# GpSimd in place of ScalarE for the first term of the mixed streams, tiles 0 to 11

**Trace summary.** One profiled execution on the slowest core, in us unless ns is written; L12 is line 12 of the kernel. 1 busy time (PEld: TensorE's weight loads), 2 busy tenths in 40 slices (PEclk: granted clock), 3 DMA queues, 4 the chain that ended last, 5 costly groups with the idle time before them and its releaser, 6 DMA issues.

```text
span 2289.4 us, 49436 instructions; the slowest of 8 cores (2278.1 to 2289.4 us)
## 1 busy us (share of the span) xinstructions
PE 2125.0 (93%) x17986; PEld 1311.4 (57%) x18272; DVE 1552.4 (68%) x3318; ACT 1130.1 (49%) x1568; POOL 195.7 (9%) x337
## 2 busy tenths in 40 slices
PE   4899999999999999999899999999999999998876
PEld 3788777777767766655554444445444544444433
DVE  5899787777777776544310018898489866898196
ACT  4888766666656655443242232366425743343341
POOL 2233211111111111110000000000000000000100
PEclk8999999999999999999999999999999999999987
DMA  9999799999999999999567768698877878678568
GB/s 255 319 318 322 128 119 119 121 123 121 122 119 120 121 120 124 126 127 112 176 194 220 219 212 265 197 300 261 266 239 213 293 260 267 219 229 285 173 239 324
DMA packets 177836, 462.81 MB, mean 202 GB/s; under 512 B 11616, under 2 KB 11904, under 8 KB 165504
## 3 DMA queue, kind: packets, MB, share of 16 engines
q0 software_dynamic: 58336, 163.86, 46.3%
q1 hardware_dynamic: 119264, 295.77, 40.5%
HBM read 489.22 MB, written 144.71 MB: 277 GB/s over the span
## 4 chain that ended last, share of the span: by engine, by line
PE 67%; DVE 17%; DMA 6%; issue 5%; ACT 3%; SPq 0%; DVEq 0%; ACTq 0%; POOLq 0%
PE psm L940 24%; PE psq L838 18%; PE pss L863 7%; PE pv L879 7%; DVE probs L1483 2%; PE pskv L824 2%; PE pskv L821 2%; PE psy L1059 2%; PE psT L803 1%; DVE Tb L1670 1%; DVE ub L1668 1%; PE psD L1043 1%; DVE Sm L1673 1%; DMA xt<-xk 1%; DVE vb L1675 1%
## 5 line engine op out<-in xcount | busy, mean ns | idle before, releaser
L940 PE MATMUL psm<-wsl,actT 128*128 128x512 bf16 x3984 | 911.2, 380 | 14.1 <-DMA wsl<-wbt_bf_d 5.1
L1483 DVE TENSOR_TENSOR probs<-pss,mask 128x1024 f32<-128x1024 f32 (+7 forms) x585 | 534.3, 939 | 186.8 <-PE pss L863 163.3
L940 PEld LDWEIGHTS psm<-wsl,actT 128*128 128x128 bf16 x4096 | 393.4, 98 | 456.3 <-issue 13.9
L1198 ACT ACTIVATE probsT<-probs 128x1024 bf16<-128x1024 f32 (+1 forms) x436 | 454.6, 1046 | 360.0 <-DVE probs L1483 355.0
L838 PE MATMUL psq<-lnT_own,wq_bf 128*128 128x512 bf16 x1878 | 473.3, 379 | 13.5 <-issue 3.5
L879 PEld LDWEIGHTS pv<-vt,probsT 128*128 128x128 bf16 x3446 | 229.3, 98 | 110.7 <-issue 26.2
L879 PE MATMUL pv<-vt,probsT 128*128 128x129 bf16 x3446 | 270.7, 221 | 16.5 <-DVE attn_out L1472 5.4
L1496 DVE TENSOR_TENSOR xs<-psm,xs 128x512 f32<-128x512 f32 x128 | 87.2, 686 | 287.3 <-PE psm L940 193.9
L1214 ACT ACTIVATE xb<-xs,nm 128x512 bf16<-128x512 f32 x128 | 92.1, 719 | 377.1 <-DVE xs L1496 368.5
L863 PE MATMUL pss<-q_bf,kfm 128*128 128x128 bf16 x3446 | 265.1, 219 | 14.2 <-ACT q_bf L1176 6.0
L838 PEld LDWEIGHTS psq<-lnT_own,wq_bf 128*128 128x128 bf16 x2048 | 183.7, 98 | 155.6 <-issue 8.4
(11 more groups left out here) (178 smaller groups left out, 1735.2 us busy)
## 6 DMA issues: line engine op xcount, KB each, us to landing
wsl<-wo_bf_d SPq DMA_DIRECT2D x64, 1024.0 KB, 8.2
wsl<-wbt_bf_d SPq DMA_DIRECT2D x64, 1024.0 KB, 8.6
xt<-xk SPq DMA_DIRECT2D x48, 1024.0 KB, 10.0
wq_bf<-wq POOLq DMA_DIRECT2D x128, 256.0 KB, 17.9
wo_bf_d<-wo POOLq DMA_DIRECT2D x32, 1024.0 KB, 21.1
wbt_bf_d<-wbt POOLq DMA_DIRECT2D x32, 1024.0 KB, 24.5
x_d<-xs SPq DMA_DIRECT2D x128, 256.0 KB, 9.2
xbuf<-x_d POOLq DMA_DIRECT2D x12, 2048.0 KB, 13.1
```

What stands on the lines that cost most here:

```text
L940: ins = pe.matmul(psm[t][:], actT[st % 2][:, f, 128 * t:128 * (t + 1)], wsl[k % 4][:, ff, :], start=(f == 0), stop=(f == NF - 1 and st < 2))
L1198: act.activation(probsT[:, n % 3, 0:w], probs[:, n % 2, 0:w], AF.Exp, scale=SLOPES[h]).then_inc(s_ex, 1)
L1483: ins = v.tensor_tensor(probs[:, n % 2, 128 * pos:128 * (pos + cnt)], pss[n % 2][:, 128 * pos:128 * (pos + cnt)], mask[:, 128 * b:128 * (b ...
```

**Starting point.**

- time of the kernel, median of 3 (range): 2293.53 us (2293.48 to 2297.05)
- profiled execution, span of its slowest core: 2289.4 us
- spans of the 8 cores: 2278.1 to 2289.4 us
- mean granted TensorE clock, both dies: 0.985
- TensorE matmul busy: 2125.0 us, 93%
- VectorE busy: 1552.4 us, 68%
- ScalarE busy: 1130.1 us, 49%
- GpSimd busy: 195.7 us, 9%
- first terms (48 on ScalarE, L1241): 56.6 us
- further terms (144 on VectorE, L1736): 175.1 us

**Computes.**

```python
x_norm = x * jax.lax.rsqrt(jnp.mean(x * x, axis=-1, keepdims=True) + RMS_EPS)
H_res = sinkhorn_log((x_norm @ W_res.T).reshape(B, T, n, n) + H_res_base)
H_pre = jax.nn.softmax(x_norm @ W_pre.T + H_pre_base, axis=-1)
H_post = jax.nn.softmax(x_norm @ W_post.T + H_post_base, axis=-1)
g = jax.nn.sigmoid(gate)[0]
H_res = (1.0 - g) * I + g * H_res
x_streams = x.reshape(B, T, n, C)
x_pre = jnp.einsum('btnc,btn->btc', x_streams, H_pre)
y = x_pre @ W_branch
x_mixed = jnp.einsum('btij,btjc->btic', H_res, x_streams)
return (x_mixed + jnp.einsum('btc,btn->btnc', y, H_post)).reshape(B, T, nC)
...
x = x + _L0_ffn_ref(_layernorm(x, axis=-1), ...)
```

**Patch.** The four instructions per tile that make the first terms move from ScalarE's program into GpSimd's, where they become `tensor_scalar` (multiply, add) with the same operands and the same semaphore `s_fi`. They stand between the tile loads and stores: the first terms of tile t+1 come ahead of the store of tile t in GpSimd's order. Two waits are written out that GpSimd's earlier loads also have (the store that frees the buffer, and the norm that reads it).

```diff
         load_in(0)
         load_in(1)
         for q in range(3):
+            first_terms(4 * q)
+            first_terms(4 * q + 1)
             store_out(4 * q)
             load_in(4 * q + 2)
+            first_terms(4 * q + 2)
             store_out(4 * q + 1)
             load_in(4 * q + 3)
+            first_terms(4 * q + 3)
             store_out(4 * q + 2)
             store_out(4 * q + 3)
...
+        def first_terms(t16):
+            q, u = t16 // 4, t16 % 4
+            g.wait_ge(d_xb[in_slot(t16)], 16 * loads_of_slot(t16))
+            g.wait_ge(s_hc, q + 1)
+            if t16 >= 1:
+                g.wait_ge(s_mx, 16 * (t16 - 1) + 12)
+            if t16 >= 3:
+                g.wait_ge(d_xo[out_slot(t16)], 16 * stores_of_slot(t16 - 3))
+            if 3 <= t16 <= 10:
+                g.wait_ge(s_na, 2 * (t16 - 2))
+            for i in range(4):
+                g.tensor_scalar(xbuf[:, out_slot(t16), 1024 * i:1024 * (i + 1)],
+                                xbuf[:, in_slot(t16), 1024 * i:1024 * (i + 1)],
+                                cf[:, u, 5 * i:5 * i + 1], bi[:, u, i:i + 1],
+                                ALU.mult, ALU.add).then_inc(s_fi, 1)
...
-        def first_terms(t16, due):
-            q, u = t16 // 4, t16 % 4
-            act.wait_ge(d_xb[in_slot(t16)], 16 * loads_of_slot(t16))
-            act.wait_ge(s_hc, q + 1)
-            if t16 >= 1:
-                act.wait_ge(s_mx, 16 * (t16 - 1) + 12)
-            for i in range(4):
-                if i:
-                    yield due + 1.3 * i
-                act.activation(xbuf[:, out_slot(t16), 1024 * i:1024 * (i + 1)],
-                               xbuf[:, in_slot(t16), 1024 * i:1024 * (i + 1)], AF.Identity,
-                               bias=bi[:, u, i:i + 1],
-                               scale=cf[:, u, 5 * i:5 * i + 1]).then_inc(s_fi, 1)
...
-                    due = (PLAN[(q, ("branch", u - 1))] if u else PLAN[(q, "coef")]) + 0.2
-                    yield due
-                    yield from first_terms(t16, due)
```

**Predicted.** TensorE, almost without a gap, was taken as the bound, so only its waits count: -7 (relief) + 12 (turns) + 2 (tiles 10 and 11) gave +7 us, shaded to +5: 2298.5 us, range 2285 to 2308.

**Effect.** New time over old: 1.0057, so slower.

The kernel with the change took 2305.57 us (median), the kernel before 2293.51 us: a ratio of 1.0057, 95% interval 1.0043 to 1.0072. It is slower by 0.57%, about 13 us. The ratio leaves out one of its six executions, in which one die ran at a lower granted clock (2454.4 us), so it is not quite the ratio of the medians. In the profiled execution the spans of the eight cores run from 2293.3 to 2303.2 us.

What follows compares the result with a forecast made beforehand.

Steps and rivals of the forecast that it cites:

- Slower, and by turns of the two engines: Tiles 0, 4 and 8: GpSimd's reads and VectorE's two-SBUF-operand instructions take turns, together about +12 us; slower given 0.44.
- How those 12 us come about: Tiles 0, 4 and 8: xp late by three GpSimd operations, 3.6 us, mix by a fourth; TensorE loses 3.6 to 4.8 us each.
- Relief in tiles 10 and 11, -7 us: TensorE's 3.40 and 3.12 us waits for late xbT mostly go, with some smaller waits: about -7 us.
- The load of tile 11 later by 2 us: Tile 9's store behind 4.8 us of first terms moves this load 2 us; with turns in tiles 10 and 11, some +2 us.
- The sum: Whole kernel: -7 + 12 + 2, or +7 us, shaded to +5 since VectorE may catch some up.
- The rival: Where GpSimd meets VectorE's sum, both read side by side; only the gain stays, time 2287 us; chance 35%.

**Why the prediction was right, and where it was not.**

The main cause of the loss is that GpSimd operations that read SBUF and VectorE instructions with two inputs in SBUF take turns, in the tiles where both start on the same event; TensorE, which waits for VectorE's sum there, then waited 3.19 us in place of 0.96 us and came back at its lower clock. Four extra GpSimd operations at the head of each of the three quarters, with every first term left on ScalarE, made the kernel slower by 0.51% (interval 0.34 to 0.67%); with four memsets in the same places, which read nothing, the difference was 0.11% (-0.03 to 0.26%). The whole change made it slower by 0.57% (0.43 to 0.72%). Two engines reading one tile is not what costs: in the kernel before, ScalarE read the same tile beside VectorE's sum, and the three accumulations took 4.06 us.

**Slower, and by turns of the two engines: right.** The forecast was that GpSimd and VectorE would take turns on `xbuf` in the first tile of each quarter, at 12 us for the three tiles. With only these three tiles' first terms on GpSimd the kernel was slower by 0.53% (0.34 to 0.72%), which is 12 us on 2293.5 us. The Trainium skill ("SBUF — State Buffer", section "Who interferes with whom") says that a VectorE instruction with two SBUF inputs contends with a GpSimd instruction that reads SBUF, not with one that only writes it. The runs here agree: three accumulations took 6.22 us beside reading operations and 4.06 us beside memsets.

**How those 12 us come about: half right.** The forecast made `xp` late by three GpSimd operations, 3.6 us, all of it TensorE's wait, and priced a tile at 3.6 to 4.8 us. In the trace `xp` came 2.24 us later (6.30 us for three accumulations against 4.06 us), and TensorE's wait grew from 0.96 to 3.19 us. The rest is a term that the forecast left out: after that wait TensorE was granted 0.52 of full speed, its 1.2 GHz level, and eight matmuls took 3.42 us in place of 1.89 us. 2.23 and 1.53 us make 3.8 us per tile. That this lies within the 3.6 to 4.8 us forecast is luck: the delay was over-priced by 1.4 us and the clock, put at nothing, made that up.

**Relief in tiles 10 and 11, -7 us: wrong.** ScalarE had held TensorE up there behind the tile load, for 3.40 us at tile 10 and 3.12 us at tile 11, and the forecast took most of both away. Once ScalarE was free, the next in line was the sum, which GpSimd now slowed, and at tile 11 the load itself came later. In the changed kernel:

```profile
2076.47 0.61 PE L1011 MATMUL psF<-ident,xp_bf 128*128 128x128 bf16 x8 [1.06 <-ACT xp_bf L1257]
...
2099.40 0.76 DVE L1714 TENSOR_SCALAR xp<-xbuf,hpp 128x1024 f32<-128x1024 f32 x1 [3.77 <-DMA xbuf<-x_d]
...
2104.11 0.61 PE L984 MATMUL psF<-ident,xb 128*128 128x128 bf16 x8 [1.79 <-ACT xb L1234]
...
2111.10 0.91 PE L1011 MATMUL psF<-ident,xp_bf 128*128 128x128 bf16 x8 [4.66 <-ACT xbT L1248]
```

In the kernel before tile 11 also had a short wait, besides the 3.12 us:

```profile
2097.09 0.61 PE L964 MATMUL psF<-ident,xb 128*128 128x128 bf16 x8 [0.33 <-ACT xb L1214]
```

Tile 10's wait shrank from 3.40 to 1.06 us; tile 11's two grew from 0.33 and 3.12 us to 1.79 and 4.66 us. Together TensorE waited 7.5 us in place of 6.9 us; over the eight cores the mean was 8.2 us in place of 6.3 us. The chain that ended last in the changed kernel shows what stood before the wait of 4.66 us: the load of tile 11, then GpSimd's first terms, then VectorE's and ScalarE's work behind them.

```profile
2088.18 11.05 DMA xbuf<-x_d
...
2101.21 4.39 POOL xbuf L756 x2
...
2106.58 0.69 DVE xs L1499
...
2108.93 1.13 ACT xp_bf L1257
2110.06 0.90 ACT xbT L1248
2111.10 0.91 PE psF L1011 x8
```

With only tiles 1, 2, 3, 5, 6, 7 and 9 on GpSimd, which do not meet VectorE's sum, nothing came back either: that kernel ran at 1.0001 (0.9985 to 1.0016) of the time before.

**The load of tile 11 later by 2 us: mis-sized.** It was issued 82.0 us after the sum of tile 8 began, against 72.0 us before, 10 us later. The forecast priced GpSimd's first terms of tile 10 at 4.8 us ahead of the store; they took 9.03 us, and by then tile 8's delay had already moved the loads. VectorE then stood 3.77 us for the load. This delay is a part of the loss and not the main one. With the store put ahead of those first terms VectorE's wait for the load vanished and TensorE's wait at tile 10 grew to 3.22 us; the time from the sum of tile 8 to the end of the last dense stage was 164.3 us (mean of eight cores), against 167.7 us with the change and 161.3 us before, and the kernel still took 2302.72 us beside 2289.92 us, in one execution each.

**The sum.** The forecast was +5 us (7 by its terms, shaded), the result about +13 us. The price of the collisions in tiles 0, 4 and 8 stood (12 us forecast, 12 us with these tiles alone). Tiles 9 to 11 were to give back 5 us in all (-7 and +2); measured by the time from the sum of tile 8 to the end of the last dense stage, 167.7 us with the change against 165.3 us with only tiles 0, 4 and 8 on GpSimd, they cost some 2.4 us, in one profiled execution of each kernel.

The rival, that the two engines read side by side and only a gain remains, is ruled out by the durations of both engines' instructions: at tile 8 VectorE's three accumulations took 6.30 us in place of 4.06 us, and GpSimd's four operations 9.15 us in place of the 4.72 us that they took apart from the sum.

**What to carry to other kernels.**

Before work goes to an idle GpSimd, look at what VectorE does at the moment when that work is released: if both are released by one event, the GpSimd work reads SBUF and VectorE then runs instructions with two inputs in SBUF, the mean of the groups will understate the cost, and the instances will show it. Work that stood beside instructions with one input in PSUM and one in SBUF ran without loss: in the changed kernel 28 of the 48 branch terms of core 7 overlapped with a GpSimd operation, and they took 1.27 us each, as the other 20 did. And when a wait is taken off the path, price what is next in line behind it, and whether the new wait is long enough that TensorE comes back at its lower clock.

**What the runs showed of the hardware.**

- Taking turns was cheaper than the two durations end to end. The chain of waits of the changed kernel, at tile 8, has VectorE's accumulations one by one:

```profile
2007.08 2.03 DVE xp L1721
...
2009.21 2.05 DVE xp L1721
...
2011.35 2.04 DVE xp L1721
```

  They follow at 2.13 to 2.14 us, each 0.75 us longer than alone (1.28 us), and the GpSimd operations, 1.19 us alone, start between them, from the second on also 2.13 us apart. The two durations end to end would be 2.47 us. So only a part of an instruction's visible time keeps the other engine out.
- The turns were not always one for one. At tile 8 of the changed kernel GpSimd's first operation had been running for 0.74 us when the first accumulation began, and the engines alternated (6.30 us for three accumulations). With the store of tile 9 put ahead, the accumulation of tile 10 and GpSimd's first operation began within 0.05 us of each other on seven of the eight cores; there GpSimd's four operations kept their full pace (4.73 us) and one accumulation lasted 5.86 us. On the eighth core GpSimd had begun 0.6 us earlier, and the engines alternated. What decides between the two is not shown.
- A memset on GpSimd left the two-input accumulations alone (4.06 us) but not the single-input `tensor_scalar` f32 in SBUF, which took 1.43 us in place of 0.75 us (2.32 us in 4 of the 24 cases over the eight cores). That `tensor_scalar` runs through 1024 elements in 0.75 us where an accumulation takes 1.28 us, and the Trainium skill ("SBUF — State Buffer", section "Who interferes with whom") says that VectorE in a 2-port performance mode contends with GpSimd; if the shorter time comes from such a mode, which no run here shows, this row agrees.
- In the rows shown TensorE kept its full clock after waits of 0.96 and 1.65 us (eight matmuls in 1.89 us) and came back at 1.2 GHz after 3.12 and 3.19 us (3.62 and 3.42 us). The length of the wait alone does not decide it. In the changed kernel the clock stayed up after 3.12 us on core 3 (tile 4) and after 3.21 us on core 4 (tile 8); with the memsets it fell after 2.39 us on core 7 (tile 4), and eight matmuls took 3.50 us.
